# Sums and norms transposed in the sums' bank, behind a step's heads

## The edit

- The sums of the first three groups (`SUMS` 0 to 2) and norms 1 to 4 are transposed into `sum_ps` instead of `turn_ps`, straight behind a step's heads instead of at its end. The steps are 11, 19 and 26 for sums (10, 18 and 26 before, at the end) and 2, 13, 21 and 28 for norms (1, 12, 20 and 28 before, at the end). Sum 3 still goes to `turn_ps`.
- Output chunks of halves 1 and 3 are made two in each of two steps instead of four in one.
- The first output chunk of halves 0, 2, 4 and 6 waits until the norm is read out of `sum_ps`.
- VectorE does a step's residual in the step of its turn, behind the maximum, and the last residual ahead of the low heads of step 30. ScalarE makes a norm's high part behind the step's exponential. Its GELU table load stands one place earlier.
- In the tail gate-and-up (2, 0) stands ahead of the down products 2 and 3.

```diff
@@ -76,10 +76,12 @@
 NTH = {unit: n for n, unit in enumerate(PROJ)}
 
 
 OUT_AT = {}
 for _h in range(HALVES - 2):
     for _c in range(HCH):
-        OUT_AT.setdefault(4 * _h + 5 + (_c if _h % 2 == 0 else 0), []).append((_h, _c, None))
+        _step = _c if _h % 2 == 0 else _c // 2 if _h < HALVES - 3 else 0
+        OUT_AT.setdefault(4 * _h + 5 + _step, []).append((_h, _c, None))
 for _s, _h, _d in ((LAST_STEP + 4, HALVES - 2, 0), (LAST_STEP + 6, HALVES - 1, 0), (LAST_STEP + 7, HALVES - 2, 1),
                    (STEPS, HALVES - 1, 1)):
     OUT_AT.setdefault(_s, []).extend((_h, _c, _d) for _c in range(HCH))
@@ -88,8 +90,9 @@
              (HALVES - 1, 1): STEPS}
 
 
-SUM_TURN_AT = {GSTEPS * m + 10: m for m in range(LAST)} | {STEPS - 1: LAST}
-LN_TURN_AT = {1: 1} | {GSTEPS * G + 12: G + 2 for G in range(ALL_GROUPS - 1)}
+SUM_TURN_AT = {11: 0, 19: 1, 26: 2}
+LN_TURN_AT = {2: 1, 13: 2, 21: 3, 28: 4}
 
 
 SPLITS = {2: ("wo", 0, 0), 3: ("wo", 0, 1), 5: ("wk", 1, 0), 6: ("wk", 1, 1), 7: ("ctx", 0, 0), 8: ("ctx", 0, 1),
@@ -171,6 +174,7 @@
 
         gate_up_ps = [[proj_ps[0][:, :], proj_ps[1][:, :]], [scores_ps[:, 0, :], scores_ps[:, 1, :]]]
         down_ps = [heads_ps[:, i, 0:P] for i in (0, 1)]
+        sum_as_turn = sum_ps[:, :].rearrange("p (a b) -> p a b", b=P)
 
         x_loaded = [sem(f"x_loaded{i}") for i in range(3)]
         w_loaded = {(n, a): sem(f"{n}{a}_loaded") for n in ("wq", "wk", "wv", "wo") for a in (0, 1)}
@@ -210,6 +214,12 @@
         def norm_cols(k):
             _, g, first, n = NORMS[k]
             return slice(g * GTOK + first * P, g * GTOK + (first + n) * P)
+        def norm_ps(k):
+            return sum_as_turn if 1 <= k <= 4 else turn_ps[:, :, :]
+        def turned_ps(m):
+            return sum_as_turn if m < LAST else turn_ps[:, :, :]
 
         def unit_cols(d):
 
@@ -334,18 +344,18 @@
             ln_z(1)
             split_values_low()
             for s in range(STEPS):
-                if s - 1 in LN_TURN_AT:
-                    h_low_part(LN_TURN_AT[s - 1])
-                if s in LN_TURN_AT and s > 1:
-                    k = LN_TURN_AT[s]
-                    ln_rstd(k)
-                    ln_z(k)
-                    if k == 4:
-                        add_bias(0)
-                        add_bias(1)
                 if s in SPLITS:
                     pool.wait_ge(probs_done, s)
                     split(*SPLITS[s])
+                if s in SUM_TURN_AT:
+                    k = SUM_TURN_AT[s] + 2
+                    ln_rstd(k)
+                    ln_z(k)
+                if s in LN_TURN_AT:
+                    h_low_part(LN_TURN_AT[s])
+                    if LN_TURN_AT[s] == 4:
+                        add_bias(0)
+                        add_bias(1)
             ln_rstd(5)
             ln_z(5)
             h_low_part(5)
@@ -364,14 +374,17 @@
                 act.wait_ge(w_loaded[n, 0], 16)
                 act.activation(w_hi[n, 0][:, :], w_raw[n][:, :], ACT.Copy).then_inc(split_hi[n], 1)
 
-            def ln_out(k):
+            def h_raw_out(k):
 
 
                 a, _, first, n = NORMS[k]
                 cols = norm_cols(k)
                 act.wait_ge(ln_turned, k + 1)
-                act.activation(h_raw[:, cols], turn_ps[:, first:first + n, :].rearrange("p a b -> p (a b)"), ACT.Identity,
-                               scale=g_col[:, a:a + 1], bias=be_col[:, a:a + 1]).then_inc(h_done, 1)
+                act.activation(h_raw[:, cols], norm_ps(k)[:, first:first + n, :].rearrange("p a b -> p (a b)"),
+                               ACT.Identity, scale=g_col[:, a:a + 1], bias=be_col[:, a:a + 1]).then_inc(h_done, 1)
+            def h_high(k):
+                cols = norm_cols(k)
                 act.wait_ge(h_done, k + 1)
                 act.activation(h_hi[:, cols], h_raw[:, cols], ACT.Copy).then_inc(h_hi_done, 1)
 
@@ -426,20 +439,23 @@
 
             act.wait_ge(ln_loaded, 32)
             split_high("wk")
-            ln_out(0)
+            h_raw_out(0)
+            h_high(0)
             split_high("wq")
             split_high("wv")
             for unit in FIRST_UNITS:
                 proj_copy(unit)
             for s in range(STEPS):
-                if s - 1 in LN_TURN_AT:
-                    ln_out(LN_TURN_AT[s - 1])
                 if s >= 2:
                     heads_high(s - 2)
+                if s in LN_TURN_AT:
+                    h_raw_out(LN_TURN_AT[s])
                 units = next_units(s)
                 for unit in units[:len(units) // 2]:
                     proj_copy(unit)
                 exp(s)
+                if s in LN_TURN_AT:
+                    h_high(LN_TURN_AT[s])
                 for unit in units[len(units) // 2:]:
                     proj_copy(unit)
                 if s >= 1:
@@ -447,18 +463,22 @@
                 proj_copy(("v", s, 0, None))
                 if s + 1 in SUM_TURN_AT:
                     sum_copy(SUM_TURN_AT[s + 1])
+                if s == STEPS - 2:
+                    sum_copy(LAST)
+            act.activation(table_out[:, :], minus_half[:, 0:1], ACT.Gelu)
             heads_high(STEPS - 2)
-            act.activation(table_out[:, :], minus_half[:, 0:1], ACT.Gelu)
             probsT_copy(STEPS - 1)
             heads_high(STEPS - 1)
             gelu(0, 0)
             gelu(0, 1)
             sum_copy(4)
-            ln_out(5)
+            h_raw_out(5)
+            h_high(5)
             gelu(1, 0)
             gelu(1, 1)
-            ln_out(6)
+            h_raw_out(6)
+            h_high(6)
             for d, j in ((2, 0), (2, 1), (3, 0), (3, 1)):
                 gelu(d, j)
 
@@ -535,7 +555,8 @@
                 pairs = slice(G % 2 * GPAIRS + first, G % 2 * GPAIRS + first + n)
                 dve.wait_ge(sum_turned, m + 1)
                 dve.wait_ge(z_done, Z_AFTER[G])
-                dve.tensor_tensor(xs[:, pairs, :], turn_ps[:, first:first + n, :], xs[:, pairs, :], ALU.add)\
+                dve.tensor_tensor(xs[:, pairs, :], turned_ps(m)[:, first:first + n, :], xs[:, pairs, :],
+                                  ALU.add)\
                     .then_inc(res_done, 1)
 
             def gate_up(d, j):
@@ -559,17 +580,17 @@
             split_low("wq")
             ln_stats(1)
             for s in range(STEPS):
-                if s - 1 in SUM_TURN_AT:
-                    add_residual(SUM_TURN_AT[s - 1])
                 less_max(s)
+                if s in SUM_TURN_AT:
+                    add_residual(SUM_TURN_AT[s])
                 if s >= 2:
                     heads_low(s - 2)
-                if s - 1 in SUM_TURN_AT:
-                    ln_stats(SUM_TURN_AT[s - 1] + 2)
+                if s in SUM_TURN_AT:
+                    ln_stats(SUM_TURN_AT[s] + 2)
                 normalise(s)
 
+            add_residual(LAST)
             heads_low(STEPS - 2)
-            add_residual(LAST)
             ln_stats(5)
             dve.wait_ge(small_loaded, 32)
             heads_low(STEPS - 1)
@@ -583,9 +604,10 @@
             for p in (0, 1):
                 y_out(p)
             h_low_part(6)
+            gate_up(2, 0)
             for p in (2, 3):
                 y_out(p)
-            for d, j in ((2, 0), (2, 1), (3, 0), (3, 1)):
+            for d, j in ((2, 1), (3, 0), (3, 1)):
                 gate_up(d, j)
             for p in range(PAIRS // 2, PAIRS):
                 y_out(p)
@@ -602,10 +624,8 @@
                 return pe.matmul(dst, l_lo, r_hi, start=False, stop=stop)
 
             def ln_turn(k):
-                if k == 1:
-                    pe.wait_ge(probsT_done, 1)
-                elif 1 < k < 5:
-                    pe.wait_ge(probsT_done, next(s for s in LN_TURN_AT if LN_TURN_AT[s] == k))
+                if 1 < k < 5:
+                    pe.wait_ge(res_done, k - 1)
                 elif k == 5:
                     pe.wait_ge(probsT_done, STEPS)
                 elif k == 6:
@@ -613,7 +633,7 @@
                 _, _, first, n = NORMS[k]
                 for i in range(first, first + n):
                     pe.wait_ge(z_done, Z_AFTER[k] - n + i - first + 1)
-                    mm = pe.transpose(turn_ps[:, i, :], z[:, i, :], ident[:, :])
+                    mm = pe.transpose(norm_ps(k)[:, i, :], z[:, i, :], ident[:, :])
                 mm.then_inc(ln_turned, 1)
 
             def proj(unit):
@@ -669,10 +689,10 @@
             def turn(s):
                 pe.wait_ge(probs_done, s + 1)
                 wait(pe, probsT_done, s)
-                if s in SUM_TURN_AT:
-                    pe.wait_ge(res_done, SUM_TURN_AT[s] + 1)
-                if s in LN_TURN_AT or s == 0:
-                    pe.wait_ge(h_done, LN_TURN_AT.get(s, 0) + 1)
+                if s == 0:
+                    pe.wait_ge(h_done, 1)
+                if s == STEPS - 1:
+                    pe.wait_ge(res_done, LAST + 1)
                 for m in range(4):
                     mm = pe.transpose(turn_ps[:, m, :], probs[:, s % 2, m, :], ident[:, :])
                 mm.then_inc(turn_full, 1)
```

(26 more changed lines are left out.)

## The computation

```python
DIM, HEADS, DHEAD, CTX_DIM = (128, 16, 64, 96)
FF_HID = 4 * DIM
def _attn(x, ctx, Wq, Wk, Wv, Wo, bo):
    q, k, v = heads_of(x @ Wq), heads_of(ctx @ Wk), heads_of(ctx @ Wv)
    attn = softmax(einsum("bihd,bjhd->bhij", q, k) * DHEAD ** -0.5)
    return merge(einsum("bhij,bjhd->bihd", attn, v)) @ Wo + bo

h = _ln(x, g1, be1)
x = _attn(h, h, Wq1, Wk1, Wv1, Wo1, bo1) + x
h = _ln(x, g2, be2)
x = _attn(h, context, Wq2, Wk2, Wv2, Wo2, bo2) + x
h = _ln(x, g3, be3)
a, gate = split(h @ Wp + bp)
x = a * gelu(gate) @ W2 + b2 + x
```

## Baseline

| what | us |
|---|---|
| median of 3 runs | 198.61 (198.19 to 198.78) |
| profiled execution | 198.28 |
| its span, slowest core | 196.5 |
| spans of the 8 cores | 194.0 to 196.5 |
| TensorE products busy | 181.0 |
| VectorE busy | 136.8 |
| ScalarE busy | 127.7 |
| GpSimd busy | 65.6 |

### Profiler output for the unedited kernel

How to read it: one execution, slowest core, us unless ns; L and a number is a source line. 1 busy time by engine, 2 the same in 40 slices (tenths; PEclk the granted TensorE clock), 3 DMA queues, 4 the chain that set the end, 5 groups by cost and what they waited for, 6 DMA issues and landing times.

```text
span 196.5 us, 6757 instructions; the slowest of 8 cores (194.0 to 196.5 us)
## 1 busy us (share of the span) xinstructions
PE 181.0 (92%) x2852; PEld 148.8 (76%) x2852; DVE 136.8 (70%) x279; ACT 127.7 (65%) x242; POOL 65.6 (33%) x113
## 2 busy tenths in 40 slices
PE   6968989999999998999999989999989999698991
PEld 6944768787787786877777868788878877598991
DVE  1380768988784798788838988877399898348450
ACT  3286588876765768767756787777466875574330
POOL 1209519155555026555400356400004900315000
PEclk9999999999999999999999999999999999999999
DMA  4996170300000000000000000000000000000101
GB/s 99 275 248 180 40 220 0 112 5 3 0 5 0 3 3 0 3 3 3 2 3 0 5 3 0 3 3 0 3 3 2 3 3 3 0 0 5 53 13 43
DMA packets 3822, 6.67 MB, mean 34 GB/s; under 512 B 944, under 2 KB 2352, under 8 KB 3792
## 3 DMA queue, kind: packets, MB, share of 16 engines
q1 hardware_dynamic: 3504, 6.23, 11.4%
q10 hardware_dynamic: 288, 0.00, 0.1%
HBM read 5.71 MB, written 0.52 MB: 32 GB/s over the span
## 4 chain that ended last, share of the span: by engine, by line
PE 64%; DVE 15%; ACT 7%; issue 5%; DMA 5%; SPq 1%; POOL 0%; ACTq 0%; DVEq 0%
PE proj_ps L600 11%; PE proj_ps L601 8%; PE proj_ps L602 8%; PE scores_ps L663 7%; PE heads_ps L690 5%; DMA wv_raw<-in_wv 5%; PE turn_ps L677 5%; PE sum_ps L600 4%; PE sum_ps L602 4%; PE sum_ps L601 4%; DVE row_max L508 3%; PE heads_ps L745 3%; DVE probs L511 3%; DVE row_sum L517 2%; ACT keys L389 2%
## 5 line engine op out<-in xcount | busy, mean ns | idle before, releaser
L508 DVE TENSOR_REDUCE row_max<-scores_ps 128x8 f32<-128x512 f32 x32 | 22.1, 689 | 21.2 <-PE scores_ps L663 21.2
L405 ACT ACTIVATE heads_hi<-heads_ps 128x512 fp32r<-128x512 f32 x32 | 19.1, 596 | 24.9 <-PE heads_ps L690 24.9
L517 DVE TENSOR_REDUCE row_sum<-probs 128x8 f32<-128x512 f32 x32 | 21.9, 683 | 10.3 <-ACT probs L399 9.4
L663 PEld LDWEIGHTS scores_ps<-keys,queries 64*64 64x64 f32 x1024 | 17.8, 134 | 10.8 <-issue 5.5
L528 DVE TENSOR_TENSOR heads_lo<-heads_ps,heads_hi 128x512 fp32r<-128x512 f32 x32 | 21.8, 681 | 4.3 <-ACT heads_hi L405 4.3
L275 POOL TENSOR_TENSOR var_eps<-mean_var,eps_sb 128x4 f32<-128x4 f32 (+1 forms) x7 | 1.4, 201 | 67.8 <-DVE mean_var L486 67.8
L389 ACT ACTIVATE keys<-proj_ps 128x512 f32<-128x512 f32 (+1 forms) x36 | 19.4, 545 | 5.6 <-PE proj_ps L602 5.3
L521 DVE TENSOR_TENSOR probs<-probs,row_inv 128x512 f32<-128x512 f32 x32 | 22.2, 695 | 1.1
L511 DVE TENSOR_TENSOR probs<-scores_ps,row_max 128x512 f32<-128x512 f32 x32 | 22.1, 692 | 1.1
L663 PE MATMUL scores_ps<-keys,queries 64*64 64x64 f32 x1024 | 22.2, 224 | 0.7 <-ACT queries L389 0.7
L399 ACT ACTIVATE probs<-probs 128x512 f32<-128x512 f32 x32 | 20.0, 625 | 3.7 <-DVE probs L511 3.6
(11 more groups left out here) (112 smaller groups left out, 400.4 us busy)
## 6 DMA issues: line engine op xcount, KB each, us to landing
wq_raw<-in_wq SPq DMA_DIRECT2D x2, 512.0 KB, 7.1
wo_raw<-in_wo SPq DMA_DIRECT2D x2, 512.0 KB, 8.2
wk_raw<-in_wk SPq DMA_DIRECT2D x1, 512.0 KB, 6.7
wv_raw<-in_wv SPq DMA_DIRECT2D x1, 512.0 KB, 9.4
wp_raw<-in_wp SPq DMA_DIRECT2D x1, 512.0 KB, 6.0
out_y<-xs SPq DMA_DIRECT2D x8, 64.0 KB, 1.5
c_raw<-in_ctxT SPq DMA_DIRECT2D x1, 384.0 KB, 10.7
wk_raw<-in_wk SPq DMA_DIRECT2D x1, 384.0 KB, 8.0
```

What stands on the lines that cost most here:

```text
L508: dve.tensor_reduce(top, sc, AX_X, ALU.max).then_inc(max_done, 1)
L517: dve.tensor_reduce(row_sum[:, s % 2, :], e, AX_X, ALU.add).then_inc(norm_sum_done, 1)
L663: mm = pe.matmul(scores_ps[c * SEQ:(c + 1) * SEQ, r, (2 * j + b) * SEQ:(2 * j + b + 1) * SEQ], queries[rows, chunk, cols], keys[rows, chun ...
```

## Measured

The edit saved 2.6% of the run time.

The changed kernel took 193.63 us (192.25 to 194.14, median of 4 runs), the kernel before 198.4 us (198.19 to 198.78, 4 runs). The ratio is 0.974 with a 95% interval of 0.969 to 0.979, so it is faster by 2.1 to 3.1%. A second measurement, on another chip, gave 193.17 against 198.62 us, ratio 0.974 (0.969 to 0.978).

What follows compares the result with a forecast made beforehand. TensorE was taken as the bound, busy 181.0 of 196.5 us. Waits of 2.3 + 1.4 + 1.9 + 0.7 = 6.3 us, less 1.5 returning, gave 198.6 - 4.8 = 193.8 us, range 192.0 to 196.2.

Steps and rivals of the forecast that it cites:

- The last residual: Tail: the last turn of the probabilities waits 1.9 us for it; put before the low heads it may keep 0.2 us.
- Transposes behind the heads in the sums' bank: Steps' ends: waits of 2.3 and 1.4 us for the probsT copy go, less about 1.2 returning and 0.1 for bank order.
- three returns of 0.4 us: Heads, in up to three steps: the late probsT copy, covered only by the scores, returns about 1.2 us in all.
- Gate-and-up ahead of two down products: Tail: down products wait 0.7 us for an output add; a gate-and-up product placed there removes that wait.
- The way to the other side: Residual-to-norm chain under two steps: three norms' transposes and query projections each wait 1.2 us or more: 199.3 us; slower, chance 0.06.

## Looking back

### Why the prediction was right

It forecast 193.8 us, and 193.63 were measured. The direction and the size were right, but the close agreement is partly luck: one term was too big, its reason shows at one of five waits only, and the cores' granted clock was not in the sum.

- **The main cause.** TensorE's idle time: the kernel is bound by it (181.0 of 196.5 us busy), and the waits that the change aimed at, 3.7 us for the copy of the probabilities ahead of transposes of sums and norms, 1.9 us for the last residual and 0.7 us ahead of a down product, are gone in every core. Of these 6.3 us, 2.1 came back as other waits, which leaves 4.2. Cores that kept the full clock (a mean of 0.995 or more) went from a median span of 194.3 to 190.0 us, 4.3 less.
- **The last residual, forecast at 1.7 us (1.9 less a remainder of 0.2).** Right. With the residual put back behind the low heads, and the GELU table load with it behind the high heads, the wait of 1.9 us returned and full-clock cores took 192.0 us, 2.0 more. In the changed kernel the residual ends inside the heads, with no remainder.
- **Transposes behind the heads in the sums' bank, forecast at 3.7 - 1.2 - 0.1 = 2.4 us.** Over-sized. That the late copy of the probabilities would hold up the heads instead was right. The forecast counted three returns of 0.4 us: a wait of 1.0 us less scores of 0.62, behind a copy made late by VectorE's residual and statistics. But the wait of 1.0 us stood ahead of norm 1 (0.96 us, at 26.75 us), before VectorE had any residual to do; the copy that the forecast named, ended at 76.73 us, was followed by a wait of 0.67. What came back was five waits ahead of the heads, 1.7 us together, plus 0.4 at the turns. One of the five, 0.63 us, follows a wait of ScalarE of 1.66 us for VectorE behind a residual and statistics; ahead of the other four, of 0.24 to 0.33 us, ScalarE had waited 0.5 us at most, and its exponential and a copy of keys or queries stand ahead of the copy of the probabilities. With the old bank, places and output steps put back and the tail kept, full-clock cores took 191.7 us, so this part is worth 1.7 us.
- **Bank or place.** Another bank at the old places (for the sums and norms 1 to 3) and the new places in the old bank each gave the whole 1.7 us (190.05 and 190.0 us against 191.7). With the bank alone, 1.3 us of the waits came back for GpSimd's norm and 0.5 us ahead of the heads; with the place alone, 1.7 us ahead of the heads and 0.8 us at the turns. Why both end at the same span was not tried apart. The wait of the kernel before came from sharing a bank: its sum's transposes could start only 0.14 us after the copy of the probabilities ended (67.69 to 67.83 us). The Trainium skill, "PSUM — Partial Sum Buffer", section "PSUM bank collisions raise a hardware error", asks for semaphores by bank and quadrant of 32 partitions, or simply by bank, and not by address; by that rule a transpose over all 128 partitions cannot follow into the part of the bank already read. No run here tried to.
- **Gate-and-up ahead of two down products, forecast at 0.7 us.** Right as far as seen: the 0.7 us wait is gone in every core. The tail's changes alone brought full-clock cores from 194.3 to 191.7 us, 2.6 less, and without the residual's 2.0 that leaves 0.6 us. It was not tried alone.
- **The spread of the output chunks.** Not priced in the forecast, and worth nothing: with the chunks of halves 1 and 3 in one step again, full-clock cores took 190.05 us.
- **What the forecast left out: TensorE's clock.** In the kernel before, 3 of 8 cores of the profile fell to half clock right after the 1.9 us wait for the residual, some 3.4 us long, and one of them took 1.5 us longer from that residual to the next than a core that kept its clock (9.85 against 8.34 us). The time is that of the slowest core, so such a core can set it; in that profile another did, with a late last store. With the residual and the table load put back, 33 of 56 cores had a fall and the kernel took 197.4 us, where three variants of the kernel without the wait had one in 25 of 80 cores on the same chip. So falls are more frequent with the wait. What this is worth in time is not shown. On one chip the time went down by 198.6 - 193.2 = 5.4 us where the full-clock span went down by 194.3 - 189.8 = 4.5, but the time less that span differs between kernels without the wait too: 3.4 and 3.6 us in the two measurements of the changed kernel, 5.0 with the output chunks in one step, against 4.3 for the kernel before on that chip.
- **The way to the other side**, a chain from residual to norm to low parts too slow for its two steps, did not come: the new waits for it (`POOL h_lo`) are 0.2 us or none.

What stays open: how much of the time the clock's fall is worth, as it differs from execution to execution, why bank and place are worth the same, and what the place of the GELU table load alone does.

### What to carry to other kernels

When transposes wait for a bank that another engine empties, move them to a bank or a place where nothing waits; one of the two was enough here. Then look for the chain behind that wait: if it is late for a reason that stays, here mostly ScalarE's order, with the exponential and a projection's copy ahead, part of the gain comes back one instruction further on (2.1 of 3.7 us). Read that reason at each of the waits, and not at one for all. In a tail, put first on an engine what the bound engine needs next, and remember that an idle gap of TensorE can cost more than its length where the clock falls behind it (1.5 us behind a gap of 1.9).

### What was not expected of the hardware

The same idle stretch in the tail was followed by a fall of the granted clock to half in some cores and not in others of one execution: in 6 of 16 cores of the two profiles with the 1.9 us wait (the kernel before, and the changed one with the residual's order put back), in 0 of 48 of the six without it. A second place for such falls is start-up, which no part of the change touches: it had them in 13 of the 64 cores of the eight profiles. Core 0 of the kernel with the chunks in one step:

```profile
10.00:14.00 4.00, 2.16 (x7) 1.74 (x8) 3.64 (x10) 3.35 (x5) 0.00 (x0) 0.83 0.98 330
14.00:18.00 4.00, 4.00 (x14) 2.75 (x13) 0.16 (x3) 2.39 (x4) 3.58 (x6) 0.74 0.88 252
18.00:22.00 4.00, 3.31 (x43) 2.18 (x42) 0.79 (x2) 1.79 (x3) 3.53 (x5) 1.00 0.00 0
```

TensorE was busy for 2.16 of 4 us there, and the clock was still low in part of the next 4 us, in which it was busy throughout. Such a fall makes time and full-clock span disagree: the kernel with the other bank alone had the changed kernel's full-clock span and a time 1.4 us longer than its first measurement, on another chip, and the slowest core of its profile (193.3 us) is one with a fall at start-up.
